# The first layer's loop of a two-layer vision tower: the next tile's norm ahead of the residual on VectorE, the next tile's patch product ahead of the turned queries and keys on TensorE

**Profile.** The page is one execution under the profiler, slowest core; times in us unless marked ns, Lnnn a source line. Parts: engine busy times, 40 slices in busy tenths (PEclk is TensorE's granted clock), DMA queues, the critical chain, the costliest instruction groups (busy, mean ns, idle before and its releaser), DMA issues. The chain is left out here.

```text
span 542.3 us, 11847 instructions
## 1 busy us (share of the span) xinstructions
PE 498.7 (92%) x3814; PEld 418.8 (77%) x3814; DVE 380.1 (70%) x1009; ACT 280.1 (52%) x684; POOL 194.8 (36%) x257
## 2 busy tenths in 40 slices
PE   8989999999998888689999999999999998989994
PEld 8778877877786666468778888888888886877874
DVE  5554366466456767547898878778788787799884
ACT  4220321322223334547667776776776787665751
POOL 4232123132133311365464553543643601243311
PEclk9998999999999999999999999999999999999997
DMA  8934342432504100000000000000000000000000
GB/s 302 391 110 164 116 149 90 153 131 81 176 27 158 25 2 1 1 0 2 1 1 1 2 0 0 0 0 0 0 0 0 2 2 0 2 10 26 19 25 16
DMA packets 10992, 29.64 MB, mean 55 GB/s; under 512 B 2192, under 2 KB 3408, under 8 KB 10704
## 3 DMA queue, kind: packets, MB, share of 16 engines
q1 hardware_dynamic: 10960, 29.23, 16.0%
HBM read 27.98 MB, written 1.25 MB: 54 GB/s over the span
## 5 line engine op out<-in xcount | busy, mean ns | idle before, releaser
L378 POOL TENSOR_TENSOR h<-h,scaled 114x256 f32 (+1 forms) x88 | 68.5, 779 | 43.2 <-ACT scaled L695 36.5
L330 POOL TENSOR_TENSOR small<-small,half 114x1 f32<-114x1 f32 x44 | 28.6, 650 | 135.8 <-DVE small L966 135.8
L561 ACT ACTIVATE p_exp<-sc,cst 114x608 f32<-114x608 f32 x66 | 48.1, 794 | 26.8 <-DVE sc L1047 26.8
L2010 PE MATMUL bz<-ebuf 128*128 128x256 f32 x256 | 59.0, 383 | 0.0
L569 ACT ACTIVATE pt<-tb 114x456 f32<-114x456 f32 x66 | 34.4, 556 | 35.4 <-PE tb L1978 35.3
L2010 PEld LDWEIGHTS bz<-ebuf 128*128 128x128 f32 x256 | 47.9, 192 | 5.9
L1978 PE MATMUL tb<-cst,p_exp 114*114 114x114 f32 x352 | 44.1, 266 | 6.2 <-ACT pt L569 3.7
L2156 PE MATMUL score<-v,pt 114*114 114x137 f32 x352 | 48.5, 282 | 0.0
L695 ACT ACTIVATE scaled<-bank,gl 114x256 f32<-114x256 f32 x88 | 38.8, 471 | 18.1 <-PE bank L1897 10.3
L1978 PEld LDWEIGHTS tb<-cst,p_exp 114*114 114x114 f32 x352 | 35.2, 134 | 15.4 <-ACT pt L569 7.0
L2156 PEld LDWEIGHTS score<-v,pt 114*114 114x114 f32 x352 | 43.9, 178 | 1.8
(11 more groups left out here) (210 smaller groups left out, 1315.6 us busy)
## 6 DMA issues: line engine op xcount, KB each, us to landing
ebuf<-in_w_in SPq DMA_DIRECT2D x16, 512.0 KB, 4.3
ebuf<-in_w_out SPq DMA_DIRECT2D x16, 512.0 KB, 5.1
x_raw<-in_x_tiles SPq DMA_DIRECT2D x11, 342.0 KB, 3.1
out<-h SPq DMA_DIRECT2D x10, 114.0 KB
raw<-in_w_a SPq DMA_DIRECT2D x4, 256.0 KB, 4.2
ebuf<-in_fc SPq DMA_DIRECT2D x1, 1024.0 KB, 4.9
ebuf<-in_proj SPq DMA_DIRECT2D x1, 1024.0 KB, 7.0
raw<-in_w_a SPq DMA_DIRECT2D x2, 384.0 KB, 5.4
```

The lines of the kernel that those rows point to most:

```text
L378: gp.tensor_tensor(h[0:R, t, :], h[0:R, t, :], scaled[0:R, e % 4, :], ALU.add).then_inc(moe_acc, 1)
L561: act.activation(p_exp[0:R, :, b * S:(b + 1) * S], sc[0:R], ACT.Exp, bias=cst[0:R, CB + b:CB + b + 1], scale=SCALE).then_inc(exps, 1)
L2010: last = pe.matmul(bz[:, m * D:(m + 1) * D], ebuf[:, 0, c * D + m * P:c * D + (m + 1) * P], ebuf[:, 1, c * D:(c + 1) * D], start=(c == 0 a ...
```

**Old kernel.**

| what | us |
|---|---|
| time, median of 3 runs | 544.42 (544.4 to 547.71) |
| the profiled execution's own time | 544.11 |
| its span | 542.3 |
| TensorE (PE) busy over the span | 498.7 (92%) |
| VectorE (DVE) busy | 380.1 (70%) |
| ScalarE (ACT) busy | 280.1 (52%) |
| GpSimd (POOL) busy | 194.8 (36%) |
| one round of the loop (104.48 to 124.20) | 19.72 |
| in it: PE, DVE, ACT, POOL busy | 18.65, 10.85, 5.34, 5.35 |
| granted TensorE clock in it | 1.00 |

**Task.**

```python
proj = jnp.einsum('bnd,ed->bne', patches, W) + b          # patch product
h = jnp.concatenate([cls, proj], axis=1) + pos_embed      # rows of a tile
# first layer: attention on the normed rows, 16 heads of 16
n = (h - mean(h)) / jnp.sqrt(var(h) + eps)
q, k, v = split_heads(n @ Wq.T), split_heads(n @ Wk.T), split_heads(n @ Wv.T)
q, k = _apply_rope(q), _apply_rope(k)
scores = jnp.where(causal, -jnp.inf, jnp.einsum('bhtd,bhsd->bhts', q, k) * scale)
out = jnp.einsum('bhts,bhsd->bhtd', jax.nn.softmax(scores, axis=-1), v)
h = h + merge_heads(out) @ Wo.T                           # the residual
# then: experts of the first layer, second layer's attention and its two feed-forward parts
```

**Patch.** In the loop's round, VectorE's `a1_normed(t + 1)` goes ahead of `a2_res(t - 1)`, and TensorE's `a1_patch(t + 1)` goes ahead of `a1_qT(t)` and `a1_kT(t)`. No instruction is added, dropped or altered; the written-out tiles before and after the loop stay as they are.

```diff
@@ block.vector, a_step(t) @@
                 a2_lo(t - 1)
                 a1_k(t, (1,))
                 a1_moments(t + 1)
+                a1_normed(t + 1)
                 a2_res(t - 1)
-                a1_normed(t + 1)
@@ block.tensor, a_step(t) @@
                 a1_turn(t - 1)
                 combine(t, (4, 5, 6, 7))
                 a2_pv(t - 1)
+                a1_patch(t + 1)
                 a1_qT(t)
                 a1_kT(t)
-                a1_patch(t + 1)
                 a2_wo(t - 1)
```

**Predicted.** TensorE bounds the loop, waiting twice a round on one VectorE stream. Six rounds at 0.73 to 0.87 us (4.4 to 5.2 us) and about 0.4 us once were summed to some 5.2 us: 549.6 us, range 546.8 to 551.6.

**After the run.** The edit cost 0.83% of the run time.

The changed kernel takes 548.75 us (median of 12 runs, 548.29 to 550.1) against 544.34 us for the kernel before, run beside it (12 runs, 542.44 to 547.71). The ratio is 1.0083, with a 95% interval of 1.0067 to 1.0098: slower by 4.4 us. The span of the profiled execution is 547.1 us.

A forecast was written before the change was run, and what follows sets the result against it.

The forecast's parts named there:

- The size of a round's delay: In each loop round, late turned keys delay VectorE's first key mask and what follows: 0.73 to 0.87 us.
- The norm's move gives nothing: On VectorE in the loop: the norm waits for GpSimd's root, and the residual's 0.42 us already ran inside that wait.
- The term that missed: In front of the first tile behind the loop: the later residual adds about 0.4 us once.
- the allowance of 0.1 us a round for ScalarE: On ScalarE in the loop: making the queries ahead of the high half may add 0.1 us.
- The way to the other side: In the loop: first mask and low half not delayed, 0.49 us wait freed each round; six rounds return 3 us, 541.5 us.

**Why the prediction was right.**

The prediction was 549.6 us, range 546.8 to 551.6; measured were 548.75 us. The change is slower by 4.4 us, 0.8%.

**Main cause.** The patch product is put ahead of the turned keys on TensorE, so the keys end 2.63 us after the round's reciprocal instead of 0.47 us. They had 1.46 us of slack; for the rest VectorE, which here takes its work in the written order, stands idle: its first key mask starts 2.66 us after the round's reciprocal instead of 1.93 us. The low half, the second mask, the addition to the patch product, its moments and the norm all stand behind that mask and slip by the same 0.73 us, and the next round can't turn its rows before the norm. Rounds went from 19.72 to 20.46 us; six rounds are 4.4 us. With the patch's move alone the rounds were 20.46 us too and the kernel took 549.86 us (544.05 for the kernel before beside it; the rounds make 4.4 us of that, and the trace lost 1.56 us more behind the loop, with a drop of the granted clock). The Trainium skill, page "PSUM — Partial Sum Buffer", section "Engine vs sequencer instructions", says that VectorE's queue is strictly first in, first out. The trace agrees: with the patch product complete at 149.57 and the keys missing until 150.00, VectorE idled for 0.65 us rather than take the addition that stood two masks further on.

**The size of a round's delay: right, at the lower end of the sum.** It was put at 0.73 us from the stretch that patch and transposes fill together, with 0.1 us more if ScalarE's copies of the queries held the high half. Those copies did come first (149.81 to 150.23), and the low half starts 0.74 us later than before, so they added at most 0.01 us and not 0.1 us: the loss sits at the lower end, 4.4 us of the 4.4 to 5.2 us that was summed. The upper end was summed wrongly as well: 0.73 and 0.1 us make 0.83 us a round and 5.0 us in six, not 0.87 and 5.2.

**The norm's move gives nothing: right.** The norm waits for GpSimd's root, and the residual ran inside that wait. With the norm's move alone the kernel took 543.79 us, a ratio of 1.0001 (0.9984 to 1.0019), and the norm's idle time went from 0.27 to 0.66 us. The softmax had 1.56 us of room, where over 1 us was said.

**The term that missed.** The forecast added about 0.4 us once, behind the loop, as the later residual would delay the first tile there. The changed kernel is 2.75 us behind at the first tile behind the loop and 2.78 us behind at the next, and the loop's 4.42 us alone make the measured difference: nothing was added. The way from the loop's last reciprocal to that tile's grew by 0.73 us (16.89 to 17.62), with the patch's move alone as with both, and by 0.02 us with the norm's move alone: the later residual costs nothing there. This term, and the allowance of 0.1 us a round for ScalarE, make up nearly all of the 0.85 us by which the forecast lay too high. That the total fell so close is in part luck, as single kernels came out up to 1.4 us above what their rounds account for.

**The way to the other side didn't come.** It was that the first mask would not be held and the 0.49 us wait ahead of the turned rows would go, for 541.5 us. The mask was held by 0.73 us and the wait stayed at 0.49 us. It went only when the addition to the patch product was moved too: with it ahead of the first mask, in the idle time there, the wait was gone and the kernel took 546.32 us, with rounds of 19.94 us, still 0.22 us longer than before the change. Even so the late keys cost more than the early patch returned.

**The wait that grew is not what bounds the changed kernel.** Only the wait ahead of the output projection grew, from 0.33 to 1.03 us, and it invites the reading that the low half is at fault. With the low half ahead of the first mask (and ScalarE's high half ahead of the queries) that wait fell to 0.27 us, but the rounds only from 20.46 to 20.28 us. In all six kernels (the two of the change and four variants) the round is the norm's start after the reciprocal plus 14.2 us. In five the turned rows waited 0.49 to 0.65 us for the norm. In the one with the addition moved ahead they no longer waited: there TensorE's own stretch from the late projection on, 2.91 us, ended with the norm, so the wait of 1.08 us ahead of the projection had come to count.

**What to carry to other kernels.**

Before moving a long product ahead of a short one on TensorE, hold the delay of each result against the time that it lies unread. The patch product takes 2.35 us (126.55 to 128.90). The keys lay unread for 1.46 us before VectorE's first mask, and the swap delayed them by 2.16 us: 0.7 us over. The patch product lay unread for 0.74 us, as its reader stood behind both masks, so finishing it earlier served one that wasn't waiting. As VectorE takes its work in the order written, an earlier product returns something only together with the matching move of its reader: here that brought back 0.52 of the 0.74 us a round, and the pair of moves still didn't pay. And where several waits in a loop hang on one stream, don't read the loss from the wait that grew: measure every kernel from one fixed instruction of the round, look for the instruction whose start follows the round's length, and check that the next engine really waits for it.

**What the runs showed of the hardware.**

**TensorE's clock drops at different places of the same program.** Stretches of 10 us with their granted clock (us, busy time of PE, PEld, DVE, ACT and POOL, PEclk, DMA share, GB/s). The kernel before:

```profile
50.00:60.00 10.00, 9.92 (x60) 8.45 (x61) 2.82 (x6) 2.55 (x4) 2.39 (x2) 0.83 0.39 125
```

The changed kernel:

```profile
200.00:210.00 10.00, 7.52 (x51) 6.41 (x52) 6.22 (x14) 3.19 (x7) 0.12 (x1) 0.83 0.00 1
```

The instructions ahead of 60 us are the same in both kernels, yet of the two only the kernel before drops there, from the upper level of 2.4 GHz to the lower of 1.2 GHz (the clock is 0.50 from 52 to 54 us), with PE busy for 9.24 of the 10 us from 40 us on, and comes to the loop's first reciprocal 1.67 us later. The changed kernel has PE busy for the same 9.24 us there and for 9.69 us from 50 to 60 us, and its clock stays at 1.00. It loses 1.62 us between 196.72 and 210.56 of the kernel before instead (199.50 to 214.96, 15.46 us against 13.84); two more drops, at 230 us in the changed kernel and at 240 us in the kernel before (0.83 each), cancel each other. All four variants drop at 50 us, and of them the one with the patch's move alone and the one with the addition moved drop at 200 us too, so the places don't follow the change. In the loop the clock is 1.00 in both. Whoever compares two such traces at one late point would put some 1.6 us wrongly to the change; differences within the loop are free of it. What starts a drop wasn't tried.

**VectorE's norm takes twice its time when GpSimd's cast has started before it.** In the loop it takes 0.82 us, from 153.58, with GpSimd's cast of the images running from 153.50 to 154.25 (in five of six rounds; in the last the cast is a shorter one, 0.43 us, and the norm takes 0.50 us). The second tile's norm, ahead of the loop, shows both cases. In the kernel before the cast starts 0.09 us ahead of it:

```profile
27.64 0.76 POOL L323 CAST xs<-x_raw 128x684 fp32r<-128x684 f32 x1
27.73 0.82 DVE L971 TENSOR_SCALAR xn<-h,small 114x256 f32<-114x256 f32 x1 [0.67 <-POOL small L330]
```

In the changed kernel the cast starts 0.22 us behind it:

```profile
27.75 0.41 DVE L971 TENSOR_SCALAR xn<-h,small 114x256 f32<-114x256 f32 x1 [0.67 <-POOL small L330]
27.97 0.80 POOL L323 CAST xs<-x_raw 128x684 fp32r<-128x684 f32 x1 [0.26 <-DMA x_raw<-in_x_tiles]
```

The Trainium skill, page "SBUF — State Buffer", section "SBUF: two separate sides", says that VectorE and GpSimd share a pair of ports. A VectorE instruction in a mode with two ports, or with two inputs in SBUF against a GpSimd instruction that reads SBUF, and a GpSimd instruction shut each other out: the one that starts first holds the pair for its whole length, and the other is blocked. The trace agrees that the order of the starts decides and that the norm is held, but not in full: behind the cast's end at 154.25 another 0.41 us would end at 154.66, and the norm ends at 154.40; spans on GpSimd are rough. In which mode the norm runs, the trace doesn't show. As the norm ends the stream that bounds the round, this 0.41 us should be on the path wherever the turned rows wait for the norm. The changed kernel's last round bears that out: with the norm at 0.50 us the turned rows waited 0.15 us for it instead of 0.49 us, and started 6.79 us after the round's reciprocal instead of 7.11 us. It wasn't tried to move the cast in the other rounds.
